# Unit-matrix multiplies on TensorE between the turned tiles of a quantized linear

### What is the reference?

```python
def _smooth_quant_linear(x, w):
    amax_x = jnp.max(jnp.abs(x), axis=0)
    amax_w = jnp.max(jnp.abs(w), axis=0)
    s = jnp.sqrt(jnp.maximum(amax_x, EPS) / jnp.maximum(amax_w, EPS))
    s = jnp.maximum(s, EPS)
    xs = x / s
    ws = w * s
    x_scale = jnp.maximum(jnp.max(jnp.abs(xs), axis=-1, keepdims=True), EPS) / QMAX
    w_scale = jnp.maximum(jnp.max(jnp.abs(ws), axis=-1, keepdims=True), EPS) / QMAX
    x_q = jnp.clip(jnp.round(xs / x_scale), -QMAX, QMAX)
    w_q = jnp.clip(jnp.round(ws / w_scale), -QMAX, QMAX)
    return x_q @ w_q.T * x_scale * w_scale.T

h = _smooth_quant_linear(xe, guw)      # [512, 512] @ [512, 512]: lin == 0
gate, up = jnp.split(h, 2, axis=-1)
a = jax.nn.silu(gate) * up
return _smooth_quant_linear(a, dw)     # lin == 1
```

### What was edited?

Three calls of `keep_clock` are added, all in the first linear only: four records before the wait for the weights' scales, four before the first turned tile, and two before each of the seven other turned tiles. That is 22 matmuls of the unit matrix, 128x512 bf16, into PSUM bank 5, which nothing else uses in this stage.

```diff
+                if lin == 0:
+                    keep_clock(4)
                 pe.wait_ge(wsr, lin + 1)
                 for t in range(TT):
                     ins = over(ps[:, WSC_BANK, t * P:(t + 1) * P], wsc, t)
                 ins.then_inc(wsp, 1)
                 for g in range(len(turns)):
                     if g == TT:
                         pe.wait_ge(xsi, lin + 1)
+                    if lin == 0:
+                        keep_clock(4 if g == 0 else 2)
                     turned(g)
```

### Where does the old version spend its time?

One profiled execution on the slowest core, in us unless ns is written; L12 is line 12 of the kernel. 1 busy time (PEld: TensorE's weight loads), 2 busy tenths in 40 slices (PEclk: granted clock), 3 DMA queues, 4 the chain that ended last, 5 costly groups with the idle time before them and its releaser, 6 DMA issues.

```text
span 487.6 us, 9465 instructions; the slowest of 8 cores (481.4 to 487.6 us)
## 1 busy us (share of the span) xinstructions
PE 436.1 (89%) x3298; PEld 303.6 (62%) x3298; DVE 339.2 (70%) x512; ACT 242.6 (50%) x325; POOL 89.1 (18%) x100
## 2 busy tenths in 40 slices
PE   0798999999999935757999999999999999999997
PEld 0565665566664524333885885867858778587683
DVE  3677989989877879786386686573875838838131
ACT  1569556565543425652475554463553636636020
POOL 5456444545421003012600000000000000000000
PEclk9998899999999966757999999999999999999999
DMA  5976757453477922010698478475584765843001
GB/s 122 295 206 156 128 146 170 104 173 94 103 150 231 307 96 87 1 44 1 194 284 252 136 202 278 138 218 201 177 271 135 231 226 139 272 115 125 2 1 43
DMA packets 59775, 76.23 MB, mean 156 GB/s; under 512 B 6544, under 2 KB 43920, under 8 KB 59344
## 3 DMA queue, kind: packets, MB, share of 16 engines
q1 hardware_dynamic: 58576, 75.51, 53.8%
q10 hardware_dynamic: 1152, 0.12, 0.2%
HBM read 70.50 MB, written 0.92 MB: 146 GB/s over the span
## 4 chain that ended last, share of the span: by engine, by line
PE 63%; DVE 12%; issue 7%; ACT 6%; DMA 6%; SPq 2%; POOL 2%; DVEq 1%; POOLq 0%; ACTq 0%
PE ps L1310 18%; PE ps L1312 18%; PE ps L1311 18%; PE ps L1466 3%; DMA spread_c<-in_upT 2%; SPq L484 2%; DMA room<-decays 1%; DMA spread_c<-cums 1%; PE ps L1553 1%; DMA cums<-worka 1%; DVE win L944 1%; DVE wsc L1140 1%; PE ps L1453 1%; PE ps L1450 1%; PE ps L1535 1%
## 5 line engine op out<-in xcount | busy, mean ns | idle before, releaser
L1310 PE MATMUL ps<-bT,win 128*128 128x256 bf16 x256 | 70.1, 274 | 0.1
L1312 PE MATMUL ps<-bT,win 128*128 128x256 bf16 x256 | 70.1, 274 | 0.0
L1311 PE MATMUL ps<-cT,win 128*128 128x256 bf16 x256 | 70.1, 274 | 0.0
L1310 PE MATMUL ps<-bT,worka 128*128 128x256 bf16 x256 | 69.8, 273 | 0.0
L1311 PE MATMUL ps<-cT,worka 128*128 128x256 bf16 x256 | 69.8, 273 | 0.0
L1312 PE MATMUL ps<-bT,workb 128*128 128x256 bf16 x256 | 69.8, 273 | 0.0
L1290 DVE TENSOR_TENSOR gs<-cacc,ps 128x512 f32<-128x512 f32 x32 | 21.8, 681 | 56.6 <-ACT cacc L825 56.4
L825 ACT ACTIVATE cacc<-ps 128x512 f32<-128x512 f32 x32 | 18.8, 588 | 64.0 <-PE ps L1312 64.0
L817 ACT ACTIVATE xn<-gs 128x512 bf16<-128x512 f32 x32 | 20.1, 629 | 59.0 <-DVE gs L1290 56.7
L1293 DVE TENSOR_TENSOR spread_c<-gs,xn 128x512 bf16<-128x512 f32 x32 | 22.7, 708 | 27.0 <-ACT xn L817 27.0
L1273 DVE TENSOR_TENSOR workb<-room,worka 128x1024 bf16<-128x1024 f32 x32 | 37.4, 1221 | 2.8 <-ACT worka L647 2.8
(11 more groups left out here) (274 smaller groups left out, 974.3 us busy)
## 6 DMA issues: line engine op xcount, KB each, us to landing
room<-in_downT SPq DMA_DIRECT2D x32, 512.0 KB, 5.1
room<-in_gateT SPq DMA_DIRECT2D x30, 512.0 KB, 4.7
room<-in_upT SPq DMA_DIRECT2D x30, 512.0 KB, 5.3
room<-in_winT SPq DMA_DIRECT2D x4, 1024.0 KB, 14.6
spread_c<-cums SPq DMA_DIRECT2D x16, 256.0 KB, 5.4
room<-decays SPq DMA_DIRECT2D x64, 64.0 KB, 2.7
et<-spread SPq DMA_DIRECT2D x8, 448.0 KB
wst<-in_woutT SPq DMA_DIRECT2D x8, 256.0 KB, 7.3
```

Source lines behind the costliest of these rows:

```text
L1310: nc.tensor.matmul(dst, wh, mh, start=first, stop=False)
L1311: nc.tensor.matmul(dst, wh, ml, start=False, stop=False)
L1312: return nc.tensor.matmul(dst, wl, mh, start=False, stop=last)
```

### What were the times without the change?

| what | us |
|---|---|
| time, median of 3 runs | 488.84 (488.31 to 490.39) |
| the profiled execution's own time | 489.11 |
| span of its slowest core, core 7 | 487.6 |
| spans of cores 0 to 7 | 481.4, 486.3, 482.1, 485.5, 487.5, 482.3, 482.2, 487.6 |
| PE busy | 436.1 (89%) |
| DVE busy | 339.2 (70%) |
| ACT busy | 242.6 (50%) |
| PE in the chain that ended last | 63% |
| the products, L1553, in that chain | 1% |
| the turns, L1535, in that chain | 1% |

### What happened to the run time?

Change in run time: -0.38%.

The changed kernel took 487.28 us in the median of 13 runs (486.3 lowest), the kernel before 489.63 us in 13 runs beside it. The ratio is 0.9962 with a 95% interval of 0.995 to 0.9974, so about 489.63 * 0.0038 = 1.86 us less, and clear of the noise. The two medians differ by more, 2.35 us, because the ratio leaves out the executions in the slow state, four of the kernel before (501.78 to 523.81 us) and one of the changed kernel (512.67 us).

A forecast was written before the change was run, and what follows sets the result against it. A chain through ScalarE, VectorE and TensorE was taken to set the pace, tile by tile. A gain of 1.6 to 2.0 us less 0.3 us left 1.3 to 1.7, about 1.5 us: 487.3 us, range 485.7 to 489.0.

The forecast's parts named there:

- the clock would be up before the product: First linear: the 22 added matmuls fill TensorE's idle gaps; if they raise the clock before the product, it gets shorter.
- the gain from the product on: Product start to last turned gated tile: core 7's 8.52 us against core 0's 6.92 us, 1.6 us gained.
- the fill between the token tiles: Records between token tiles: some 0.8 us a tile against 0.64, three tiles losing up to 0.5 us, taken as 0.3.
- 2.0 us as the most: From the product on, with the clock up throughout: gain up to about 2.0 us, VectorE's gating then setting the pace.
- a turn of 0.35 us: Token tiles: a turn at the high clock level was put at perhaps 0.35 us, by estimate.
- two records of 0.45 us: Token tiles: two added unit-matrix matmuls at the high clock level were put at about 0.45 us.
- The way to a slower kernel: Clock low until the product, each token tile costing 0.64 + 0.9 us: three tiles end 2.5 us later, time 491.3 us.
- That core 4 had less to gain: First linear: core 4, nearly as long as the slowest core, had less to gain, so time falls by about 1.5 us.

### Why was the prediction right, and where a term was off?

The forecast was 1.5 us less, on the ground that the clock would be up before the product. Measured were about 1.86 us less (ratio 0.9962, 0.995 to 0.9974). The direction and the mechanism held. Two terms of the sum were off: the gain from the product on was put at 1.6 us and measured 1.98, and the fill between the token tiles was put at a cost of 0.3 us and cost nothing. The 1.6 us also came from a misread row, so it is in part luck that the forecast lies as near as it does.

**The main cause.** TensorE's clock. Before the change the slowest core took 5.67 us for the product of the first linear, and ran the first 3.85 us of it and more at a granted 0.50, the 1.2 GHz level; only its end ran at 1.00. With the unit-matrix multiplies between the turned tiles the clock stands at 1.00, the 2.4 GHz level, from the first weight tile to the end of the product on all eight cores, and the 16 matmuls take 3.61 us. The time from the last turn ahead of the linear to the last turned gated tile falls from 28.49 to 29.83 us on the eight cores to 27.71 to 27.73 us. The work behind it takes as long as before (about 0.2 us more on two cores), and the slowest core's stretch is 2.12 us shorter. It takes both parts of the change: with the two early groups of four records alone the clock was back at 0.50 when the product came, and the time was that of the kernel before (ratio 1.0012, 0.9984 to 1.0041); with the 14 records between the tiles alone the first tiles were turned among records at the low level, up to four of them at 1.28 us each, the product started up to 2.0 us later than with all the records, and no gain clear of the noise was left (ratio 0.9991, 0.997 to 1.0013).

The Trainium skill, page "TensorE: Matmul & The Clock Gate", Part 1, says that the throttled clock is the default and that activity releases it; the windows of the product, 0.50 before and 1.00 after, agree. The same part gives 426.7 and 215.7 ns from start to start of matmuls 512 wide at the two levels. The trace agrees: two records more lengthen a run of records from 1.06 to 1.91 us at the low level, 0.425 us each, and at the high level from 0.59 to 1.03 us, 0.22 us each.

**From the product to the last gated tile.** The prediction took 1.6 us from another core whose clock rose earlier, core 0, and named 2.0 us as the most. On the slowest cores it went from 8.52 us to 205.02 - 198.48 = 6.54 us: 1.98 us, the upper end. Core 0 still ran the start of its product at a granted 0.50, so it gave a lower bound and not the likely case. Its row was also misread: it has 15 of the 16 matmuls (x15), with the first one missing. The six cores with all 16 start the product 21.30 to 21.31 us after the last turn ahead of the linear. From there core 0 takes 28.66 - 21.31 = 7.35 us and not 6.92, so the row bears out 1.2 us instead of 1.6, and the sum would have been 0.9 us. The misreading moved the forecast towards the measured time: that is luck. The bound of 2.0 us was well judged, with its ground that VectorE's gating then sets the pace: the last three gated turns of the changed kernel's slowest core wait 0.58, 1.02 and 0.29 us for VectorE.

**What the records cost between the token tiles.** This step was mis-sized. The prediction added a turn of 0.35 us to two records of 0.45 us, called a tile 0.8 us and took 0.3 us off the gain. The records do take 0.45 us from start to start, but the turn takes 0.22 us, since its end overlaps the record behind it. So a tile takes 0.67 us. That is VectorE's own rhythm, which rounds one tile and clamps another in each step: its clamps start at 196.58, 197.24 and 197.91 us. With the records ahead of the token tiles left out, a core that kept its clock started the product 21.16 us after the last turn ahead of the linear, against 21.17 us with them: their price is 0.01 us. The whole product even starts 0.13 us earlier than before (21.17 to 21.18 us against 21.30 to 21.31), as a turn now takes 0.38 us instead of 0.58. That there is no room for more was shown by four records instead of two ahead of each token tile: the stretch was 1.14 us longer on every core.

**The way to a slower kernel.** The prediction's case, a clock that stays low until the product while each token tile pays for its records, with 491.3 us, occurred in none of the runs. Nearest to it came the records between the tiles without the early groups of four: on four of the eight cores all four weight tiles were turned at the low level. Even there the clock was up for the product, so the loss only cancelled the gain.

**What the sum held only in part.** The time is that of the slowest core. Before, the stretch differed by up to 1.34 us between cores, by when the clock rose in the product; now it is the same everywhere. In the mean of the cores it shrinks by 1.25 us, on the slowest profiled core, core 7, by 2.12 us, and on core 4, nearly as long, by 1.73 us. That core 4 had less to gain the prediction said. Cores 4 and 7 were also the ones that came to the experts at the low level: core 7 took 0.67 us longer in them, and core 4 began them 0.66 us later than the others. After the change it was cores 0 and 2, neither of them the slowest. So before, the cores that lost most in the first linear lost there too, and with the two early groups of four records alone it was the same (cores 1, 2, 4 and 5 had the four longest stretches and the low level before the experts). No run here shows that the change makes this second loss rarer.

### What carries over to other kernels?

When a short product stands behind sparse work on TensorE, read the granted clock of the product itself: the 16 matmuls here took 5.67 us, most of them at 0.50, against 3.61 us at 1.00. Filler multiplies pay if they raise the clock in time that is idle anyway and hold it up to the product; half of the fill gave nothing here, because it either lost the clock again or put slow records on the path. Size the fill in the waiting stretch to the rhythm of the engine that feeds it: two records a token tile cost nothing here, four cost 1.14 us in all.

### What did the runs show that was not expected?

With the fill, the stretch agrees within 0.02 us on all eight cores, where it had spread over 1.34 us before: most of the scatter between cores in this stage was the moment at which the clock rose, 22.4 us after the last turn ahead of the linear on a core with a stretch of 28.54 us, and 25.5 us on the one with 29.83. And without records ahead of the token tiles the same program kept its clock on five cores and lost it on three in one execution, with turns about 0.7 us apart on all of them; a clock that holds on one core is no proof that it holds on the others.
